# Attention scores and row maxima as four 32-column strips, with the V products of a pair split in two places

## The diff under test

Each score and each maximum product of 128 stationary columns becomes four products of 32 stationary columns, which write 32 partitions each of the same bank and stream the same 512 (or 256) columns. The V products of a pair's first block stay ahead of the pair's first score, those of its second block now come ahead of its fourth score. The step that moves a tile's output out comes after score unit 8 instead of 6.

```diff
-    MOVE_OUT_AFTER, SPREAD_AFTER = 6, 44
+    MOVE_OUT_AFTER, SPREAD_AFTER = 8, 44
...
+    STRIPS = LANES // D
...
                 for qb, key, b, to, n in parts:
-                    last = nc.tensor.matmul(max_ps[:, b, to:to + n], q_ring[0:3 * D, t % SLOTS, qb * LANES:(qb + 1) * LANES],
-                                            k_ring[0:3 * D, t // CHUNKS % 2, key:key + n], start=True, stop=True)
+                    for strip in range(STRIPS):
+                        col = qb * LANES + strip * D
+                        last = nc.tensor.matmul(max_ps[strip * D:(strip + 1) * D, b, to:to + n], q_ring[0:3 * D, t % SLOTS, col:col + D],
+                                                k_ring[0:3 * D, t // CHUNKS % 2, key:key + n], start=True, stop=True)
                 last.then_inc(maxqk_done, 1)
...
-                nc.tensor.matmul(score_ps[:, n % SCORE_BANKS, :], k_ring[0:3 * D + 2, t // CHUNKS % 2, kb * LANES:(kb + 1) * LANES],
-                                 q_ring[0:3 * D + 2, t % SLOTS, at:at + BANK], start=True, stop=True).then_inc(filled, 1)
-
-            def weigh(t, pair):
+                for strip in range(STRIPS):
+                    col = kb * LANES + strip * D
+                    last = nc.tensor.matmul(score_ps[strip * D:(strip + 1) * D, n % SCORE_BANKS, :], k_ring[0:3 * D + 2, t // CHUNKS % 2, col:col + D],
+                                            q_ring[0:3 * D + 2, t % SLOTS, at:at + BANK], start=True, stop=True)
+                last.then_inc(filled, 1)
+
+            def weigh_block(t, kb):
+
+                for quarter in range(4):
+                    last = nc.tensor.matmul(out_ps[quarter * D:(quarter + 1) * D, 0:QUARTER], v_ring[:, t // CHUNKS % 2, kb * D:(kb + 1) * D],
+                                            slot(t, kb)[:, quarter * QUARTER:(quarter + 1) * QUARTER], start=kb == 0, stop=kb == KB - 1)
+                return last
+
+            def weigh_first(t, pair):
 
                 pe.wait_ge(drained, exps_for(t, pair))
                 if pair == 0 and t > 0:
 
                     pe.wait_ge(out_moved, t)
-                for kb in (2 * pair, 2 * pair + 1):
-                    for quarter in range(4):
-                        last = nc.tensor.matmul(out_ps[quarter * D:(quarter + 1) * D, 0:QUARTER], v_ring[:, t // CHUNKS % 2, kb * D:(kb + 1) * D],
-                                                slot(t, kb)[:, quarter * QUARTER:(quarter + 1) * QUARTER], start=kb == 0, stop=kb == KB - 1)
-                last.then_inc(pv_done, 1)
+                weigh_block(t, 2 * pair)
+
+            def weigh_second(t, pair):
+
+                weigh_block(t, 2 * pair + 1).then_inc(pv_done, 1)
...
+                        if weighed:
+                            weigh_first(*weighed)
                         if t > 0 and pair == FOLD_PAIR:
                             fold(t - 1)
                         for i in range(PER_PAIR):
+                            if weighed and i == PER_KB:
+                                weigh_second(*weighed)
                             scores(t, PER_PAIR * pair + i)
```

More of the change, by code:

```diff
@@ L1211, in _ @@
                         if pair >= PV_LAG:
-                            weigh(t, pair - PV_LAG)
+                            weighed = (t, pair - PV_LAG)
                         elif t > 0:
-                            weigh(t - 1, PAIRS + pair - PV_LAG)
+                            weighed = (t - 1, PAIRS + pair - PV_LAG)
+                        else:
+                            weighed = None
+                        if weighed:
+                            weigh_first(*weighed)
                         if t > 0 and pair == FOLD_PAIR:
@@ L1222, in _ @@
                 for pair in range(PAIRS - PV_LAG, PAIRS):
-                    weigh(TILES - 1, pair)
+                    weigh_first(TILES - 1, pair)
+                    weigh_second(TILES - 1, pair)
                 fold_last()
```

## The computation

```python
def _lofi(x, Wl_q, Wl_kv, Wl_proj, bl_proj):
    q = (x.reshape(Bx, N, C) @ Wl_q).reshape(Bx, N, L_HEADS, HEAD_DIM).transpose(0, 2, 1, 3)
    xp = x.reshape(Bx, Hx // WS, WS, Wx // WS, WS, C).mean(axis=(2, 4))      # 2x2 mean: 48x48 keys
    kv = (xp.reshape(Bx, M, C) @ Wl_kv).reshape(Bx, M, 2, L_HEADS, HEAD_DIM)
    ...
    attn = jnp.einsum('bhnd,bhmd->bhnm', q, k) * SCALE
    attn = jax.nn.softmax(attn, axis=-1)
    out = jnp.einsum('bhnm,bhmd->bhnd', attn, v)
    out = out.transpose(0, 2, 1, 3).reshape(Bx, Hx, Wx, L_DIM)
    return out @ Wl_proj + bl_proj

x = x + L0(_gn(x))      # window attention and the attention above, joined along channels
x = x + L1(_gn(x))      # displaced channels, then a separable 5x5 Gaussian per position
```

## Where the time went without the edit

| what | value |
|---|---|
| time, median of 3 runs | 1764.56 us (1763.9 to 1765.79) |
| the profiled execution | 1761.48 us, span 1759.5 us |
| PE, share of the span | 90%, 10806 matmuls |
| DVE | 82% |
| POOL | 79% |
| ACT | 67% |
| granted TensorE clock, core 0 | 0.974 |

### Its profile

How to read it: one execution, slowest core, us unless ns; L and a number is a source line. 1 busy time by engine, 2 the same in 40 slices (tenths; PEclk the granted TensorE clock), 3 DMA queues, 4 the chain that set the end, 5 groups by cost and what they waited for, 6 DMA issues and landing times. The chain is left out here.

```text
span 1759.5 us, 28640 instructions; the slowest of 8 cores (580.2 to 1759.5 us)
## 1 busy us (share of the span) xinstructions
PE 1588.4 (90%) x10806; PEld 629.9 (36%) x10806; DVE 1441.9 (82%) x2129; ACT 1182.3 (67%) x2226; POOL 1392.0 (79%) x702
## 2 busy tenths in 40 slices
PE   0299799999999999999999999999999999998558
PEld 0156433333333333333333333333333333332248
DVE  7778687998889889888888988889889888870194
ACT  2388265777777777777777777777777777767442
POOL 3156246889999899989999899999899999889420
PEclk9999898999999999999999999999999999999778
DMA  9766367989999999999999999999999999999486
GB/s 293 237 174 201 74 126 157 184 180 191 198 200 206 199 198 198 199 199 201 201 199 200 207 197 193 200 203 205 202 201 201 193 199 198 202 199 201 98 235 148
DMA packets 113291, 338.43 MB, mean 192 GB/s; under 512 B 51226, under 2 KB 58746, under 8 KB 112026
## 3 DMA queue, kind: packets, MB, share of 16 engines
q0 software_dynamic: 45936, 250.89, 71.9%
q1 hardware_dynamic: 66986, 84.74, 17.0%
q10 hardware_dynamic: 224, 0.88, 0.1%
HBM read 57.80 MB, written 25.88 MB: 48 GB/s over the span
## 5 line engine op out<-in xcount | busy, mean ns | idle before, releaser
L1363 DVE TENSOR_REDUCE part_max<-max_ps 128x1 f32<-128x512 f32 x1575 | 1150.8, 790 | 150.4 <-PE max_ps L1148 150.0
L1237 ACT ACTIVATE probs<-score_ps 128x512 f32<-128x512 f32 x1944 | 1001.6, 607 | 340.3 <-PE score_ps L1161 332.0
L1300 POOL TENSOR_TENSOR prob_sum<-prob_sum,probs 128x1536 f32<-128x1536 f32 x247 | 999.5, 4046 | 5.9 <-DMA probs<-probs 5.8
L1161 PE MATMUL score_ps<-q_ring,k_ring 98*128 98x512 f16 x1944 | 650.1, 384 | 18.5 <-DMA q_ring<-maxima 6.2
L1148 PE MATMUL max_ps<-k_ring,q_ring 96*128 96x512 f16 (+1 forms) x2100 | 621.8, 361 | 18.8 <-DVE max_split L1378 7.4
L1172 PE MATMUL out_ps<-probs,v_ring 128*32 128x384 f32 x5184 | 488.7, 495 | 0.0
L1285 POOL DMA_DIRECT2D probs<-probs x319 | 421.7, 1337 | 82.8 <-PE out_ps L1172 71.6
L1161 PEld LDWEIGHTS score_ps<-q_ring,k_ring 98*128 98x128 f16 x1944 | 187.7, 97 | 512.8 <-ACT probs L1237 323.9
L1148 PEld LDWEIGHTS max_ps<-k_ring,q_ring 96*128 96x128 f16 x2100 | 201.9, 98 | 189.1 <-DVE max_split L1378 23.7
L1172 PEld LDWEIGHTS out_ps<-probs,v_ring 128*32 128x32 f32 x5184 | 136.4, 110 | 217.7 <-issue 145.3
L1300 POOL TENSOR_TENSOR prob_sum<-probs 128x1536 f32<-128x1536 f32 x36 | 126.5, 3514 | 52.4 <-issue 48.9
(11 more groups left out here) (153 smaller groups left out, 837.8 us busy)
## 6 DMA issues: line engine op xcount, KB each, us to landing
probs<-probs POOLq DMA_DIRECT2D x319, 768.0 KB, 8.3
x_ring<-x SPq DMA_DIRECT2D x18, 768.0 KB, 7.7
pieces<-x SPq DMA_DIRECT2D x8, 1536.0 KB, 23.5
q_ring<-q_parts SPq DMA_DIRECT2D x96, 96.0 KB, 6.2
q_parts<-q_st SPq DMA_DIRECT2D x24, 288.0 KB, 3.2
attention_out<-o_norm SPq DMA_DIRECT2D x36, 192.0 KB
att_late<-attention_out SPq DMA_DIRECT2D x4, 1152.0 KB, 19.9
xb<-x_mine SPq DMA_DIRECT2D x6, 576.0 KB, 21.9
```

Of the source, the lines that this page charges most:

```text
L1161: nc.tensor.matmul(score_ps[:, n % SCORE_BANKS, :], k_ring[0:3 * D + 2, t // CHUNKS % 2, kb * LANES:(kb + 1) * LANES], q_ring[0:3 * D + 2, ...
L1237: nc.scalar.activation(probs[:, kb % RING, at:at + BANK], score_ps[:, n % SCORE_BANKS, :], ACT.Exp, scale=SCALE).then_inc(drained, 1)
L1300: nc.gpsimd.tensor_tensor(whole, first, slot(t, 2 * pair), ALU.add).then_inc(adds_done, 1)
L1363: nc.vector.tensor_reduce(out, src, AX.X, ALU.max).then_inc(last_read if ends_tile(g) else max_read, 1)
```

## On the chip

Slower: a run takes 3.3% more time than it did.

The changed kernel took 1821.11 us (median), the kernel before 1764.23 us beside it: a ratio of 1.0329, 95% interval 1.0309 to 1.0349. It is slower by 57 us. The ratio leaves out the executions in which the cores of a die ran at a lower clock. The profiled execution has a span of 1817.1 us on core 4.

What follows compares the result with a forecast made beforehand. TensorE sets the pace; removing seams of 0.22 us in 324 pairs would save 71 us, to about 1693. But the transfers have only 2% left, so the joins become the bound: 1764.6 - 27 = 1738 us, range 1690 to 1815.

Steps and rivals of the forecast that it cites:

- the split of the V products at nothing: In TensorE's order in attention: splitting the V products brings the next scores earlier to ScalarE, costing nothing while it has 26% idle.
- the gain that the strips were to bring: In the attention part: fewer seams on TensorE, cut short by the transfers to 27 us, from 1764.6 to 1738 us.
- The seam: TensorE's loss around the V products of each pair: 0.10 us in, 0.12 us out, 0.22 us together, removed by strips.
- a limit on the rate of instructions: TensorE's scores and maxima in strips need roughly 26 ns an instruction; if that limits, 1836 us or more; slower overall 0.31.
- a seam that belongs to the change between f32 and f16: Around the V products: type change causes the seam, now paid twice per pair (0.22 us x 324), 1836 us or more; slower overall 0.31.
- The limit behind TensorE: After some 2% of 1370 us, 27 us, the joins and with them the ring of probabilities become the bound, at 1738 us.
- their 2% of free time: Transfer engines in attention: at 0.98 of their time with 200 GB/s, so only 2% is left for a faster TensorE.
- the 1693 that the seams' sum alone gave: TensorE in attention: both seams gone in all 324 pairs, 0.22 us each, saves 71 us, to about 1693; not all expected.

## Afterwards

### Why the prediction was wrong

The prediction said 1738 us, 1690 to 1815; the kernel took 1821.11 us, slower than before by 57.

**The main cause is a loop between TensorE and GpSimd, closed by where the second block's V products stand.** Once a tile TensorE runs the fold, the products that sum up the tile before's running sum of probabilities, and it waits for GpSimd's last add of that tile. The change moved the second block's V products of the same pair from ahead of the fold to behind it. They release GpSimd's next join, so GpSimd, done with that add, waits for the fold, three scores, the maxima between them and those products (5.1 us), while TensorE had waited for GpSimd. A tile became GpSimd's 35.8 us of work plus 5.1 us, 40.9, where it took 38.75. With only those V products put back ahead of the fold, in one pair of nine, the kernel took 1772.65 us; with the fold one pair later, 1755.46 us. Strips, instruction count and bytes were the same in both.

**The step that failed first** was to put the split of the V products at nothing: the prediction said that it brings the next scores earlier to ScalarE, "which costs nothing while it has 26% idle". It looked at who reads the scores. It did not ask who waits for the V products, and what now stands ahead of them in TensorE's order. Of the 83 us between forecast and measurement, 59 came with the split (with strips alone, the V products together as before and the output moved out after unit 6 as before, the kernel took 1762.17 us), and the other 24 are the gain that the strips were to bring and did not.

**The clock took part of it.** Behind the stall of 2.48 us the granted clock was 0.58, near the lower of its two levels, and four strips took 0.42 us instead of 0.22. From the start of the fold to those V products TensorE took 3.87 us (904.85 to 908.72). At full clock eight products of the fold's size take 0.65 us (889.19 to 889.84) and the same scores and maxima 1.52 (889.84 to 891.36), so 1.7 us of this tile went to the clock. An estimate from the average gives as much: 0.96 over 400 to 1500 us, at a lower level of one half, is some 8% of a tile of 40.85 us, 3.3 us, run at half speed, 1.6 us lost. With 68.0 us of idle TensorE at the fold in 27 tiles (2.5 us each), those 1.6 us, and nine seams of 0.24 us saved (2.2), the sum is +1.9 us a tile; the tile grew by 2.1. The Trainium skill, "TensorE: Matmul & The Clock Gate", Part 1, describes a gate that passes half of the clock's pulses after the array has been little busy; the trace agrees, with 0.58 behind 2.48 us without a product.

**The seam was read rightly.** The prediction took 0.22 us a pair for the way in and out of the V products beside 128-column products. In strips a pair takes 3.90 us instead of 4.14. With the split alone, on 128 columns, a pair takes 4.38 us and the kernel 1826.93 us. The Trainium skill, "TensorEngine Tiling (Array Packing)", Key Properties, says that a change of tiling mode drains TensorE; the traces agree, with 0.10 us in and 0.13 us out. The two ways to the slower side that the prediction named, a limit on the rate of instructions and a seam that belongs to the change between f32 and f16, did not happen: four loads and four products in strips start every 0.217 us (27 ns an instruction), no slower than one 128-column product, and the seam is gone while the change of type is still there.

**The limit behind TensorE was set too far off.** The prediction let the transfers stop the gain at 1738 us, 27 us below before, by their 2% of free time. Strips alone took 1762.17 us, no gain at all. GpSimd already kept the same pace as TensorE. In the kernel before it was busy 1030 of 1100 us, and in every tile looked at (29 in the kernel before, 29 in strips alone) the first add starts 0.08 to 0.18 us after its join lands, which is 8.2 us or more after the join's issue. In strips alone this is an idle of 2 us a tile, 57.3 us in all, most of what GpSimd has left. The free 2% of the transfers was no use to a chain that waits for each landing, and it was not a limit either: with half the adds left out they moved 208 GB/s at a share of 1.02. With joins of half the columns (the rest left out) strips took 1692.37 us, close to the 1693 that the seams' sum alone gave, and the 128-column kernel 1748.04 us. With half the adds left out instead, strips took 1721.78 us. So adds and transfers held the saving back through one chain: lighter transfers freed all of it, lighter adds 40 us of it.

**What stays open.** Putting the V products back ahead of the fold left 10 us over strips alone. The intervals of the two ratios to before overlap (0.9987 to 1.0080 and 0.9964 to 1.0033), and no run shows what the 10 us would be.

### What to carry to other kernels

Before moving a group of instructions within one engine, list who waits for its semaphore, and what blocking wait it would now stand behind: if that wait is for the very engine it releases, two engines that each look some 5% free (in strips alone TensorE was busy 1048 and GpSimd 1037 of 1100 us) take turns once a round. When the limiting engine is made faster, ask for the next engine's chain with its landings and not for its busy share; here 6% saved on TensorE was worth nothing, since GpSimd's adds and its wait for an 8.3 us landing had the same period. An idle time for which the profile names no releaser may be such a landing: compare it with the landing of the very transfer that the instruction needs. A saving that does not show can be made to show by lightening the next limit: it then tells whether it was real.

### What the runs showed of the hardware

- Four products of 32 stationary columns and 96 or 98 rows, each streaming 512 f16 columns, start every 0.217 us together with their four weight loads: side by side, at the pace of one 128-column product. With strips alone the program has 52904 instructions against 28640 and takes 0.9999 of the time; with half joins in both, it takes 55.7 us less than the 128-column program.
- GpSimd's 128x1536 f32 add took 4.14 us with half the transfer bytes and 4.09 with all: lighter transfers did not make it shorter.
- The share of the DMA engines can pass 1 in the windows (1.02 at 208 GB/s); so a share of 0.98 at 200 GB/s still left 4%.
